# Sources' places and degrees found by a search in the sorted targets instead of a table over the nodes, with the dense groups shared out anew

## What was changed

The scatter of (place, degree root) into a table over the 50,000 nodes, the gather from it, and the fill of the table in the setup are gone. In their place stands a search in the stage of masks and edge terms. The sorted targets lie in 100 rows of 125. For 4 tiles of edges at a time TensorE broadcasts the sources, VectorE compares them with the first target of each row, and TensorE multiplies the 0/1 result with the rows' differences, which yields, for each edge, the row that its source would lie in. VectorE counts in it the targets up to the source, ScalarE (sign, with a sum) the targets below it; place and degree follow from the counts. All 100 gathers of source rows are now issued in this stage. The dense stages take 36 groups in front and 16 per layer, instead of 52 and 12. In the last attention stage the diagonal products are made by VectorE instead of GpSimd.

```diff
-SHARES = [52, 12, 12, 12, 12]
+SHARES = [36, 16, 16, 16, 16]
...
+                nc.gpsimd.memset(DIFF, 0.0).then_inc(z1, 1)
+                pool.wait_ge(z1, 4)
+                nc.gpsimd.affine_select(out=DIFF, in_=DIFF, compare_op=ALU.not_equal, fill=1.0, base=0,
+                                        pattern=[[-1, C]], channel_multiplier=1).then_inc(z1, 1)
+                pool.wait_ge(z1, 5)
+                nc.gpsimd.affine_select(out=DIFF, in_=DIFF, compare_op=ALU.not_equal, fill=-1.0, base=1,
+                                        pattern=[[-1, C]], channel_multiplier=1)
+                nc.gpsimd.iota(placeI, pattern=[[1, 1]], base=0, channel_multiplier=1).then_inc(s_id, 1)
...
+                ch.add(nc.vector.tensor_scalar(S1, PT[3][0:P, 0:C], 1.0, None, ALU.add))
+                ch.add(nc.vector.tensor_scalar(NEG, PT[3][0:P, 0:C], -1.0, -0.5, ALU.mult, ALU.add))
...
-        XSRC_EARLY = C // 2
...
-                gather_x(pool, S, srcI, 0, XSRC_EARLY, s_xsrc)
+                gather_x(pool, S, srcI, 0, C, s_xsrc)
...
+                seg.spread(lg[:, :], run[:, :], tmp[:, :])
+
+
+                ch.add(nc.vector.tensor_scalar(VT[:, 0:P], DF[:, 1:P + 1], 1.0, None, ALU.add))
+                ch.add(nc.vector.tensor_copy(VT[:, P + 1:P + 2], keep[:, 0:1]))
+                nc.vector.tensor_copy(VT[:, P + 2:P + 3], lg[:, 0:1]).then_inc(s_degm, 1)
+                ch.wait()
+                nc.vector.memset(car1[:, 1:2], 0.0).then_inc(s_vt, 1)
                 dve.wait_ge(s_degr, 1)
-                nc.vector.reciprocal(mx[:, :], ls[:, :]).then_inc(s_cols, 1)
-                dve.wait_ge(s_cols, 1)
-                seg.spread(isq[:, :], mx[:, :], tmp[:, :])
+                ch.add(nc.vector.reciprocal(isq[:, :], ls[:, :]))
+                ch.link(nc.vector.reciprocal(mx[:, :], lg[:, :]))
                 nc.vector.tensor_tensor(alpha[:, :], isq[:, :], wE[:, :], ALU.mult).then_inc(s_cols, 1)
                 dve.wait_ge(s_turned, 1)
-                ch.add(nc.vector.tensor_copy(INFO[:, :, 1], banks[6][0:P, 0:C]))
-                ch.add(nc.vector.tensor_copy(WIS[:, :], banks[6][0:P, C:2 * C]))
-                ch.link(nc.vector.reciprocal(mx[:, :], lg[:, :]))
+                ch.add(nc.vector.tensor_copy(WIS[:, :], banks[6][0:P, 0:C]))
+                dve.wait_ge(s_tab, 1)
+                nc.vector.tensor_copy(TAB, banks[4][0:C, 0:D]).then_inc(s_tab, 1)
+
+                def compare_tiles(g):
+                    dve.wait_ge(s_src, g + 1)
+                    if g >= 2:
+                        dve.wait_ge(s_sel, g - 1)
+                    nc.vector.tensor_scalar(XT[0:C, 2 + g % 2, :], PT[g % 2][0:C, 0:Q * P], DF[:, 1:2], None,
+                                            ALU.is_ge).then_inc(s_ge, 1)
+
+                def count(g):
+                    dve.wait_ge(s_selc, g + 1)
+                    if g >= 2:
+                        dve.wait_ge(s_cnt, g - 1)
+                    nc.vector.tensor_tensor(CMP[:, g % 2, :, :], SELS[:, g % 2, :, 0:P],
+                                            S1[:, g * Q:(g + 1) * Q].unsqueeze(2).broadcast_to([P, Q, P]),
+                                            ALU.is_le).then_inc(s_le, 1)
+                    nc.vector.tensor_copy(SEL3[:, g * Q:(g + 1) * Q, :], SELS[:, g % 2, :, P:P + 3])
+                    dve.wait_ge(s_le, g + 1)
+                    nc.vector.tensor_reduce(NLE[:, g * Q:(g + 1) * Q], CMP[:, g % 2, :, :], AX.X,
+                                            ALU.add).then_inc(s_cnt, 1)
+
+                for g in range(EG + 2):
+                    if g < EG:
+                        compare_tiles(g)
+                    if g >= 2:
+                        count(g - 2)
...
+                dve.wait_ge(s_sgn, EG)
+                dve.wait_ge(s_cnt, EG)
+                ch.link(nc.vector.tensor_scalar(NLT, SGN, -0.5, 0.5 * P, ALU.mult, ALU.add))
+                ch.link(nc.vector.tensor_tensor(DEG, NLE, NLT, ALU.subtract))
+                ch.add(nc.vector.tensor_scalar(HIT, DEG, 0.5, None, ALU.is_ge))
+                ch.link(nc.vector.tensor_scalar(NLT, NLT, 0.5, None, ALU.is_le))
+                ch.link(nc.vector.tensor_tensor(NLT, NLT, HIT, ALU.mult))
+                ch.link(nc.vector.tensor_tensor(NLT, NLT, SEL3[:, :, 1], ALU.mult))
+                ch.link(nc.vector.tensor_tensor(S1, SEL3[:, :, 2], DEG, ALU.subtract))
+                ch.link(nc.vector.tensor_tensor(S1, S1, NLT, ALU.mult))
+                ch.link(nc.vector.tensor_tensor(DEG, DEG, S1, ALU.add))
+                nc.vector.tensor_scalar(DEG, DEG, 1.0, None, ALU.max).then_inc(s_sdeg, 1)
+                ch.link(nc.vector.tensor_scalar(NLE, NLE, -1.0, float(TC), ALU.add, ALU.mult))
+                ch.link(nc.vector.tensor_tensor(NLE, NLE, SEL3[:, :, 0], ALU.add))
+                ch.link(nc.vector.tensor_scalar(SGN, SEL3[:, :, 0], float(TC), float(C), ALU.mult, ALU.add))
+                ch.link(nc.vector.tensor_tensor(SGN, SGN, NLE, ALU.subtract))
+                ch.link(nc.vector.tensor_tensor(SGN, SGN, NLT, ALU.mult))
+                ch.link(nc.vector.tensor_tensor(NLE, NLE, SGN, ALU.add))
+                ch.link(nc.vector.tensor_scalar(NLE, NLE, -float(NOWHERE), None, ALU.add))
+                ch.link(nc.vector.tensor_tensor(NLE, NLE, HIT, ALU.mult))
+                ch.link(nc.vector.tensor_scalar(NLE, NLE, float(NOWHERE), None, ALU.add))
+                ch.link(nc.vector.tensor_copy(rowI[:, :], NLE))
+                dve.wait_ge(s_sroot, 1)
+                ch.link(nc.vector.reciprocal(HIT, ROOT))
+                ch.link(nc.vector.tensor_tensor(alphaS[:, :], WIS[:, :], HIT, ALU.mult))
...
+                nc.tensor.matmul(banks[4][0:C, 0:D], DIFF, VT, start=True, stop=True).then_inc(s_tab, 1)
+                pe.wait_ge(s_cols, 1)
+                nc.tensor.transpose(banks[6][0:P, 0:C], alpha[:, :], ident[0:C, 0:C]).then_inc(s_turned, 1)
+
+                def broadcast_sources(g):
+                    if g >= 2:
+                        pe.wait_ge(s_ge, g - 1)
+                    for a in range(Q):
+                        c = g * Q + a
+                        ins = nc.tensor.matmul(PT[g % 2][0:C, a * P:(a + 1) * P],
+                                               ident[0:C, c:c + 1].broadcast_to([C, C]), srcF, start=True, stop=True,
+                                               skip_group_check=True)
+                    ins.then_inc(s_src, 1)
+
+                def select_tiles(g):
+                    pe.wait_ge(s_ge, g + 1)
+                    if g == 0:
+                        pe.wait_ge(s_tab, 2)
+                    if g >= 2:
+                        pe.wait_ge(s_selc, g - 1)
+                    for a in range(Q):
+                        ins = nc.tensor.matmul(PZ[g % 2][0:P, a, :], XT[0:C, 2 + g % 2, a * P:(a + 1) * P], TAB,
+                                               start=True, stop=True, skip_group_check=True)
+                    ins.then_inc(s_sel, 1)
+
+                for g in range(EG + 1):
+                    if g < EG:
+                        broadcast_sources(g)
+                    if g:
+                        select_tiles(g - 1)
...
+                    act.wait_ge(s_sel, g + 1)
+                    if g >= 2:
+                        act.wait_ge(s_cnt, g - 1)
+                    nc.scalar.activation(SELS[:, g % 2, :, :], PZ[g % 2][0:P, :, :], ACT.Copy).then_inc(s_selc, 1)
+                    act.wait_ge(s_selc, g + 1)
+                    for a in range(Q):
+                        ins = nc.scalar.activation(SJ[:, a, 0:P], SELS[:, g % 2, a, 0:P], ACT.Sign,
+                                                   bias=NEG[:, g * Q + a:g * Q + a + 1],
+                                                   accum_out=SGN[:, g * Q + a:g * Q + a + 1])
+                    ins.then_inc(s_sgn, 1)
...
+                nc.scalar.activation(ROOT, DEG, ACT.Sqrt).then_inc(s_sroot, 1)
...
-        s_iscat = sem("info_scattered")
-        s_igat = sem("info_gathered")
-
         def first_moves(pool, a, b):
-            for m in range(a + XSRC_EARLY, b + XSRC_EARLY):
-                if m < C:
-                    gather_x(pool, S, srcI, m, m + 1, s_xsrc)
-                elif m < 2 * C:
-                    c = m - C
-                    scatter(pool, info_t, repI[:, c:c + 1], N, INFO[:, c, :], s_iscat)
-                elif m < 2 * C + TC:
-                    c = m - 2 * C
-                    gather_x(pool, T, dstI, c, c + 1, s_xdst)
-                else:
-                    c = m - 2 * C - TC
-                    if c == 0:
-                        pool.wait_ge(s_iscat, 16 * C)
-                    gather(pool, INFG[:, c, :], srcI[:, c:c + 1], info_t, N, s_igat)
-
-        dense(0, SHARES[0], 3 * C + TC - XSRC_EARLY, first_moves,
-              [(s_xsrc, 16 * C), (s_xdst, 16 * TC), (s_igat, 16 * C)])
+            gather_x(pool, T, dstI, a, b, s_xdst)
+
+        dense(0, SHARES[0], TC, first_moves, [(s_xsrc, 16 * C), (s_xdst, 16 * TC)])
...
```

(99 more changed lines are left out.)

## The computation

```python
edge_index = jnp.stack([src, dst])
deg = jnp.maximum(segment_sum(ones, dst, 50000), 1.0)
deg_isqrt = deg ** (-0.5)
h = relu(layernorm(x))
# convolution: node = h*deg_isqrt; N_h = segment_sum(node[src]*edge_weight, dst)*deg_isqrt
#              out = leaky((h + N_h) @ W.T + b, 0.01)
x = x + conv(h, deg_isqrt, deg_isqrt, src, dst, edge_weight, W0, b0)
h = relu(layernorm(x))
# four attention layers, each over the edges and one self loop per node:
#   alpha = leaky((h@W@a_s)[src] + (h@W@a_d)[dst] + (ea@We@a_e), 0.2), softmax over dst
#   h = layernorm(segment_sum((h@W)[src]*alpha, dst) + b) * gamma + beta
x = x + attention_layers(h, ...)
```

## Where the time went without the edit

| | |
|---|---|
| time, median of 3 runs (lowest to highest) | 2469.07 us (2465.14 to 2476.5) |
| the profiled execution's own time | 2475.16 us |
| its span in the profile | 2473.3 us |
| mean granted TensorE clock | 0.817 |
| TensorE matmul busy (share of the span) | 1761.7 us (71%) |
| VectorE | 1551.4 us (63%) |
| ScalarE | 1460.6 us (59%) |
| GpSimd | 1440.2 us (58%) |
| DMA, mean | 59 GB/s |

### Profiler output for the unedited kernel

The page is one execution under the profiler, slowest core; times in us unless marked ns, Lnnn a source line. Parts: engine busy times, 40 slices in busy tenths (PEclk is TensorE's granted clock), DMA queues, the critical chain, the costliest instruction groups (busy, mean ns, idle before and its releaser), DMA issues. The chain is left out here.

```text
span 2473.3 us, 40577 instructions
## 1 busy us (share of the span) xinstructions
PE 1761.7 (71%) x9495; PEld 1277.9 (52%) x9495; DVE 1551.4 (63%) x8307; ACT 1460.6 (59%) x7460; POOL 1440.2 (58%) x1317
## 2 busy tenths in 40 slices
PE   2778888888301888687299683599781997862997
PEld 2675555555201777553188452487440785532775
DVE  4328999999402999687255593455792555863443
ACT  0118999999301999597066593365790564961332
POOL 0657877787774555477422577221775223774887
PEclk9958999999655999788599796799795997985555
DMA  7322322332102121311211311211213013113221
GB/s 137 83 64 67 69 61 63 102 100 72 31 1 54 51 63 60 92 24 44 60 44 43 79 31 39 63 43 54 65 40 74 28 49 86 24 48 82 69 64 40
DMA packets 129687, 145.99 MB, mean 59 GB/s; under 512 B 62626, under 2 KB 90066, under 8 KB 128699
## 3 DMA queue, kind: packets, MB, share of 16 engines
q1 hardware_dynamic: 66457, 116.80, 17.6%
q0 software_dynamic: 62560, 25.82, 6.2%
q10 hardware_dynamic: 432, 0.79, 0.1%
HBM read 94.70 MB, written 68.36 MB: 66 GB/s over the span
## 5 line engine op out<-in xcount | busy, mean ns | idle before, releaser
L213 POOL DMA_INDIRECT S<-row_t,INFG x400 | 528.9, 1322 | 231.1 <-issue 231.1
L1566 POOL TENSOR_TENSOR R<-ident,aselfS 125x250 f32<-125x250 f32 x200 | 121.8, 611 | 407.5 <-PE bank L1594 312.1
L827 PE MATMUL bank<-AC,XT 128*125 128x390 f32 x800 | 329.1, 517 | 0.3
L891 ACT ACTIVATE R<-bank 125x128 f32<-125x128 f32 x1200 | 321.7, 305 | 0.0
L891 ACT ACTIVATION_READ_ACCUMULATOR R<-bank 125x1 f32 x1200 | 276.6, 239 | 0.0
L1612 PE MATMUL bank<-WCX,XT 128*125 128x130 f32 (+1 forms) x1400 | 271.9, 321 | 0.0
L1612 PEld LDWEIGHTS bank<-WCX,XT 128*125 128x125 f32 x1400 | 199.2, 205 | 47.6 <-issue 10.7
L201 PE MATMUL bank<-ident,Y 125*128 125x125 f32 x800 | 131.7, 291 | 108.8 <-ACT XT L875 55.5
L201 PEld LDWEIGHTS bank<-ident,Y 125*128 125x128 f32 x800 | 97.2, 150 | 210.2 <-issue 139.5
L213 POOL DMA_INDIRECT S<-in_x,srcI x100 | 129.6, 1296 | 125.6 <-issue 125.6
L1592 PE MATMUL bank<-R,S 125*128 125x125 f32 x800 | 184.9, 318 | 15.2 <-issue 8.0
(11 more groups left out here) (391 smaller groups left out, 5173.6 us busy)
## 6 DMA issues: line engine op xcount, KB each, us to landing
row_t<-T SPq DMA_DIRECT2D x40, 568.8 KB
R<-in_x SPq DMA_DIRECT2D x100, 224.0 KB
out_rows<-R SPq DMA_DIRECT2D x100, 224.0 KB
R<-m_t SPq DMA_DIRECT2D x5, 2734.4 KB
S<-row_t,INFG POOLq DMA_INDIRECT x400
T<-in_edge_attr SPq DMA_DIRECT2D x1, 5600.0 KB
x_t<-XB SPq DMA_DIRECT2D x50, 112.0 KB
R<-x_t SPq DMA_DIRECT2D x25, 224.0 KB
```

What stands on the lines that cost most here:

```text
L213: pool.indirect_dma_start(to, None, table, bass.IndirectOffsetOnAxis(ap=idx, axis=0), bounds_check=rows - 1, oob_is_err=False).then_inc(do ...
L827: nc.tensor.matmul(LAYERS[a][0:P, 0:3 * D + 6], h0(g, a), ACB[:, 0:3 * D + 6], start=True, stop=True).then_inc(layers_done.s, 1)
L891: ins = nc.scalar.activation(JUNK[:, a * 3 + l, :], LAYERS[a][0:P, l * D:(l + 1) * D], ACT.Square, scale=D ** -0.5, accum_out=NRM[:, g % N ...
L1566: nc.gpsimd.tensor_tensor(DGB[:, n % NS, :, :], ident[0:P, 0:P].unsqueeze(1).broadcast_to([P, 2, P]), aselfS[:, 2 * n:2 * n + 2].unsqueeze ...
```

## Forecast, written ahead of the run

The prediction took GpSimd's issue of indirect DMAs, not the dense work, to bound the stages where the change acts. Its terms: 2469 - 244 (front) + 15 (layers) + 102 (search) = 2342 us; it predicted 2345 us, range 2300 to 2400.

## Measured

New time over old: 0.9252, so faster.

The changed kernel takes 2288.99 us (median of 4 runs, 2288.44 to 2294.79) against 2472.78 us for the kernel before on the same chip: a ratio of 0.9252, with a 95% interval of 0.9218 to 0.9286. That is faster, and by 53 us more than the sum of the prediction (2342 us).

The account below looks back on a forecast made before the run.

Parts of the forecast that it names:

- That the front was held by GpSimd's issue, and its size: First dense stage: GpSimd's indirect DMA issues hold its end, which falls from 773.7 to about 530 us, 244 us less.
- That the layers take the moved groups at little cost: Layers' dense stages: about 28 us of slack takes most of 4 groups, adding 2 to 6 us each, about 15 in all.
- The price of the search: Stage of masks and edge terms: 85 us for 25 groups plus 17 for final chain and slower masks, 102 us.
- its next term: Search: ScalarE takes 2.9 us a group of tiles, 2.2 for the sums plus a copy of 512 columns at 0.68.
- GpSimd's 100 early gathers: Stage of masks and edge terms: the 100 early gathers stay inside the stage.
- The masks, which were to get slower from a lower clock: Stage of masks and edge terms: masks made at a lower clock, with the final chain of small operations, add 17 us.
- the step that failed: Last attention stage: nothing expected from the moved diagonals, as TensorE is busy nearly throughout there.

## Afterwards

### Why the time fell, and why by more than was predicted

**The main cause.** Beside the 52 groups of the first dense stage (the front) GpSimd issued 351 gathers and scatters, 1.7 us apart in the mean. The dense work was done at 658 us, the issues at 770, and the stage ended at 773. The search took away 200 of those issues and moved 50 to the stage ahead, so the front is held by its groups, and 16 of them could go to the layers' dense stages. There GpSimd's 100 gathers had left TensorE idle for 37 to 39 us before each attention stage (now 8.4), so the groups fill time that was waited away. Front: 599.7 to 346.6 us; later stages up to the last attention stage: 1479.0 to 1504.1; the search: 74.3 us.

**Neither half gives the whole.** With only the shares changed the kernel before took 2482.5 us, 8 us more than without: the front's groups were done 134 us sooner, and it waited for GpSimd all the same. With the search and the diagonals but the old shares it took 2411.0 us, 63.5 us less than the kernel before beside it, and 25.8 of these are the last attention stage (220.9 to 195.1 us), which is the diagonals' part. All together it takes 2289.0. A group costs 8.5 us in a front that its groups hold, 12.9 / 16 = 0.8 us in one that GpSimd holds, and in a layer's stage 25.1 / 16 = 1.6 us. The slack of the layers is used up by it: in the first layer the 16th group is now stored 2.8 us before the next stage, so I estimate that one more would cost its full 7.6 us, the distance of the stores there.

**That the front was held by GpSimd's issue, and its size: right.** The prediction read the last output store at 657.7 us against the last issue at 768.3 and forecast 244 us less; it is 253. It took the groups at 8.3 us from the kernel before; 8.2 is what they take now. The Trainium skill says (Perfetto Trace Analysis, "DMA Instruction — SWDGE (GPSIMD)") that the interval shown for such a DMA ends when its descriptors are made, not when its data have moved. By that, what the 351 issues held was GpSimd itself, and this case's trace agrees: one lasts 1.27 us in the records while its data land 2.7 us after issue, and the last 100 of them start 1.64 us apart without waiting for that.

**That the layers take the moved groups at little cost: right, the size somewhat low.** Forecast was 15 us for 28 us of slack a layer; the stages behind the front up to the last grew by 25.1 us against the kernel before, and by 24.5 us when only the shares were changed in the new kernel.

**The price of the search: mis-sized, 102 us forecast, 74.3 measured.** The prediction took 3.4 us for a group of 4 tiles, 85 us for 25, and had TensorE hold it: 8 products at 0.42 us, a duration read at the 0.50 clock. In the search the granted clock was 1.00, and the 8 products of a group took 1.7 us (from 94.77 to the next group's first at 96.50 us). With that alone right, its next term, ScalarE at 2.9 us, would have given about 72 us. It was mis-sized too: the prediction added the two records of a summed activation, 0.305 + 0.239 = 0.544 us for a tile, though they overlap. In the changed kernel such a sum takes 0.385 us from start to start. The timeline of the kernel before shows the same, in the next two sums 0.25 us apart:

```profile
399.74 0.27 ACT L891 ACTIVATE R<-bank 125x128 f32<-125x128 f32 x1
399.90 0.21 ACT L891 ACTIVATION_READ_ACCUMULATOR R<-bank 125x1 f32 x1
399.99 0.28 ACT L891 ACTIVATE R<-bank 125x128 f32<-125x128 f32 x1
```

ScalarE held the groups at 2.15 us, 54 us for 25. The rest of the 74.3 us is the chain of small operations (about 7 us), 6.5 us in which the stage waited at its end for GpSimd's 100 early gathers, which the prediction had put inside it (VectorE is done at 241.5 us, the next stage starts at 248.0), 3.6 us of a longer setup, and about 3 us of other differences. The masks, which were to get slower from a lower clock, were made at a mean clock of 0.89 and took 26.4 us (143.3 to 169.7) against 25.5 before.

**The last attention stage: the step that failed.** The prediction said that nothing is to be had from moving the diagonal products off GpSimd, as TensorE is busy nearly throughout there. It gave 26.5 us. What held the stage was GpSimd, not TensorE. TensorE's busy share, read without the clock of the same stretch, looks like a full load. Here is that stretch of the kernel before (start and end, length, then busy us and count of TensorE's products and weight loads, VectorE, ScalarE and GpSimd, the granted clock, the DMA share and GB/s), and then GpSimd's rows for two tiles in it (start us, us) with TensorE's weight load (PEld) for the next two:

```profile
2300.00:2350.00 50.00, 48.70 (x177) 39.05 (x177) 23.21 (x83) 17.85 (x84) 43.18 (x42) 0.50 0.27 69
```

```profile
2319.97 1.35 POOL L217 DMA_INDIRECT out_rows<-T,repNI  x1 [0.19 <-issue]
2321.62 1.20 POOL L217 DMA_INDIRECT out_rows<-T,repNI  x1 [0.30 <-issue]
2322.84 0.62 POOL L1566 TENSOR_TENSOR R<-ident,aselfS 125x250 f32<-125x250 f32 x1
2323.52 0.50 PEld L1592 LDWEIGHTS bank<-R,S 125*128 125x128 f32 x2 [0.36 <-issue]
2323.64 1.36 POOL L217 DMA_INDIRECT out_rows<-T,repNI  x1 [0.19 <-issue]
```

TensorE was busy for 48.7 of 50 us, in 177 records, at a clock of 0.50, where one product starts 0.43 us after the one before it instead of 0.22. GpSimd went through two scatters and a product in 2323.64 - 2319.97 = 3.67 us (3.68 in the mean) and waited for no other engine in between, but for two waits of 3.5 and 2.3 us in the whole stretch: the 0.30 us between two scatters stand there too when it does nothing but scatters. The program makes TensorE wait for that product before it loads the weights of the next two tiles, and from 2290 to 2450 us the load begins 0.06 to 0.08 us after the product's end, 43 times out of 43. TensorE alone would have been a little faster even at half clock: at the full one its two tiles take 1.77 us in the changed kernel (rows below), so I estimate 3.54 us at the half.

```profile
2181.92 0.70 PE L1702 MATMUL bank<-WCX,XT 128*125 128x128 f32 x4
...
2183.70 0.70 PE L1702 MATMUL bank<-WCX,XT 128*125 128x128 f32 x4
```

With the products on VectorE, in the kernel before and nothing else changed, the clock of that stretch was 1.00, TensorE left 365 records in 50 us where it had left 177, and the kernel took 2447.95 us, 26.6 us less. Put back on GpSimd in the changed kernel they cost 24.4 us (2313.34 against 2288.99) and took the clock to 0.50 again. The size follows from GpSimd's rows: 50 times 3.68 us became 50 times two scatters at 1.58 us, 26 us less. The clock had to rise for all of it: at 0.50 TensorE's 3.54 us would have left only about 7 us, by the same estimate. Why the clock stays at 0.50 beside GpSimd's pace stays open; the two runs show that the place of the products decides it.

**What ends that stage now.** The 101 scatters alone, at 1.58 us: they run from 2129.8 to 2288.2 us, while TensorE's last tiles are done at 2214. The Trainium skill (GPSIMD Engine Reference, "Key points") names GpSimd as the only engine for indirect and gather DMAs. By that, other work is what can be moved off it, as was done here; no run here tried another engine for a scatter.

**The sum.** -253.1 + 74.3 + 25.1 - 26.5 = -180.2 us, against a forecast of -127. Of the 53 us between them, 27.7 are the search, 26.5 the last stage, 9.1 the front, less 10.1 for the layers. The measured time lies below the forecast range of 2300 to 2400 us for these two large ones. Both have in part one root, a duration and a busy share of TensorE taken without looking at the clock of that stretch. It put TensorE's term above ScalarE's in the search (13 of the 85 us); the other 18 or so are ScalarE's records, added though they overlap.

### What to carry to other kernels

Before work is moved between stages, find for each stage which engine ends it: compare when its last useful output leaves with when its last DMA issue is made. Moving work into a stage that waits for a slow issuer is nearly free (1.6 us for a group of 8.5), moving it out of one gains next to nothing until the issues are cut too. Read a busy share of TensorE only beside its granted clock, and look in the timeline whose end its next instruction follows. Add records of one instruction only after looking at their starts.

### What the runs showed of the hardware

- A gather of 125 rows has a record of 1.27 us on GpSimd (median) and a scatter one of 1.19 to 1.20 us, both with 8 bytes a row and with 512. From start to start it was 1.64 to 1.76 us in the mean for gathers and 1.58 to 1.69 us for scatters (1.49 us where no other engine worked). The row's size made no difference to the record; the count of issues held the stage.
- TensorE stayed at 0.50 of its clock for some 150 us while its records made it busy for 46 to 49 of every 50, fed at GpSimd's pace. It had fallen there at about 2291 us, after three waits of 0.6, 0.6 and 1.9 us in the 18 us of products before, the last of them for GpSimd's product. With the products on VectorE and nothing else changed, its only wait between the stage's first product and 2350 us was one of 0.8 us, and the clock was 1.00 from 2270 to 2350.
- A ScalarE activation of 125 columns with a sum has two records, 0.39 and 0.19 us, and a distance of 0.385 us from start to start.
